# One shared-expert group moved from ahead of the routed experts to behind them, and the additions dealt out anew

**Profiler page.** One profiled execution on the slowest core, in us unless ns is written; L12 is line 12 of the kernel. 1 busy time (PEld: TensorE's weight loads), 2 busy tenths in 40 slices (PEclk: granted clock), 3 DMA queues, 4 the chain that ended last, 5 costly groups with the idle time before them and its releaser, 6 DMA issues.

```text
span 586.5 us, 11244 instructions
## 1 busy us (share of the span) xinstructions
PE 534.6 (91%) x3362; PEld 473.4 (81%) x3362; DVE 429.2 (73%) x1137; ACT 319.5 (54%) x696; POOL 268.3 (46%) x579
## 2 busy tenths in 40 slices
PE   6999999988999973499999998999999999998984
PEld 5886899987689972388888886888888888887864
DVE  6879989588997849857776446666666666665796
ACT  2649997264999723244454323555555555554321
POOL 4157500055550005277777503676677666665000
PEclk9979999988999995789999998999999999999998
DMA  8999000000000009422222301333333333331995
GB/s 261 339 319 68 2 1 2 1 2 0 2 1 1 1 1 361 191 106 93 100 93 102 111 10 47 109 104 109 102 110 101 108 104 110 101 101 64 318 356 187
DMA packets 57401, 63.03 MB, mean 107 GB/s; under 512 B 15008, under 2 KB 50720, under 8 KB 57344
## 3 DMA queue, kind: packets, MB, share of 16 engines
q1 hardware_dynamic: 48944, 43.74, 26.4%
q0 software_dynamic: 6480, 17.90, 8.0%
q10 hardware_dynamic: 1920, 0.67, 0.5%
HBM read 30.65 MB, written 31.65 MB: 106 GB/s over the span
## 4 chain that ended last, share of the span: by engine, by line
PE 55%; DVE 4%; issue 1%; ACT 1%; POOL 1%; DVEq 0%; ACTq 0%
PE bank L1472 16%; PE bank L1473 16%; PE bank L1474 16%; PE bank L1554 3%; PE bank L1570 3%; PE bank L1481 1%; POOL sw_lo L1130 1%; DVE YG L1375 1%; DVE h_lo L1404 0%; DVE X L1385 0%; DVE XN L1266 0%; DVE hf L1394 0%; DVE X L1367 0%; ACT h_hi L1198 0%; DVEq L911 0%
## 5 line engine op out<-in xcount | busy, mean ns | idle before, releaser
L1174 POOL DMA_INDIRECT token_out<-YS,to_row x71 | 71.7, 1010 | 53.4 <-DVE back L1441 50.1
L1137 POOL DMA_INDIRECT slots_in<-X,slot x64 | 68.1, 1064 | 31.3 <-issue 19.2
L896 PE MATMUL a_bank<-VO,E_hi 128*128 128x266 f32 x272 | 78.7, 289 | 3.2 <-DVE E_lo L690 3.2
L900 PE MATMUL a_bank<-VO,E_lo 128*128 128x266 f32 x272 | 77.7, 286 | 0.0
L898 PE MATMUL a_bank<-VO,E_hi 128*128 128x264 f32 x272 | 77.6, 285 | 0.0
L1430 DVE TENSOR_TENSOR hr<-bank,sr 128x256 f32<-128x256 f32 x71 | 30.1, 424 | 60.9 <-ACT sr L1229 60.9
L1472 PE MATMUL bank<-W_hi,XST_hi 128*128 x142 | 62.3, 439 | 0.5 <-DVE XST_lo L1446 0.5
L1229 ACT ACTIVATE sr<-bank 128x256 f32<-128x256 f32 x71 | 27.3, 385 | 64.5 <-PE bank L1474 64.5
L1472 PE MATMUL bank<-XT_hi,sw_hi 128*128 128x512 f32 x128 | 52.6, 411 | 8.2 <-POOL sw_lo L1130 6.5
L1474 PE MATMUL bank<-W_hi,XST_lo 128*128 x142 | 57.1, 402 | 0.0
L1473 PE MATMUL bank<-W_lo,XST_hi 128*128 x142 | 56.8, 400 | 0.0
(11 more groups left out here) (240 smaller groups left out, 1618.4 us busy)
## 6 DMA issues: line engine op xcount, KB each, us to landing
XS<-slots_in SPq DMA_DIRECT2D x71, 131.0 KB, 2.1
slots_in<-blank SPq DMA_DIRECT2D x7, 1179.0 KB, 14.8
YG<-token_out SPq DMA_DIRECT2D x16, 512.0 KB, 8.9
W_raw<-in_wT_dram SPq DMA_DIRECT2D x8, 768.0 KB, 13.0
X<-in_x_dram SPq DMA_DIRECT2D x8, 512.0 KB, 7.8
out_dram<-X SPq DMA_DIRECT2D x32, 128.0 KB, 3.0
token_out<-YS,to_row POOLq DMA_INDIRECT x71, 2.4
slots_in<-blank SPq DMA_DIRECT2D x1, 1048.0 KB, 14.4
```

The lines of the kernel that those rows point to most:

```text
L896: pe.matmul(O_ps[Q % 2][j][:, 0:XW + 2], E_hi[:, n % NE, cols], VO[:, kt, 0:XW + 2], start=(kt == 0), stop=False)
L900: mm = pe.matmul(O_ps[Q % 2][j][:, 0:XW + 2], E_lo[:, n % NE, cols], VO[:, kt, 0:XW + 2], start=False, stop=(kt == qt))
L1137: pool.indirect_dma_start(out=xs, out_offset=bass.IndirectOffsetOnAxis(ap=slot[k][:, t:t + 1], axis=0), in_=X[:, t, 0:RW], in_offset=None) ...
L1174: pool.indirect_dma_start(out=ys, out_offset=bass.IndirectOffsetOnAxis(ap=to_row[:, i:i + 1], axis=0), in_=YS[:, i % NYS, :], in_offset=No ...
```

**Timings so far.**

| what | us |
|---|---|
| time, median of 3 runs (lowest, highest) | 589.49 (588.95, 589.92) |
| the profiled execution: its time | 588.32 |
| its span | 586.5 |
| first and last scatter into the slots issued | 245.62, 331.96 |
| TensorE starts the last outputs ahead of the experts, after a wait for h_lo of | 350.12, 0.80 |
| VectorE normalises the first group behind the experts | 537.01 |
| TensorE starts the first products behind the experts | 541.18 |
| TensorE busy, 545 to 560 of 15 us; 560 to 580 of 20 us | 15.00; 15.12 |
| VectorE busy, 550 to 570 of 20 us | 19.07 |
| TensorE starts the last four tiles' outputs, after a wait for h_lo of | 579.66, 2.42 |
| VectorE: one hf or h_lo of 128x512; four normalisations; two XT_lo; two additions | 0.69; 1.38; 1.28; 1.28 |

**Computes.**

```python
x = L0_attn_x                                   # (2, 2048, 256) f32
x = x + attn(layernorm(x), ...)                 # causal softmax over negative distances
x = x + ffn(layernorm(x), ...)

def ffn(xt, ...):                               # 4096 tokens of 256
    scores = softmax(xt @ gate_w.T)
    _, idx = top_k(scores + gate_bias, 2)       # two of eight experts for each token
    weights = take_along_axis(scores, idx, axis=1)
    for e in range(8):
        gate_e = sum(where(idx == e, weights, 0.0), axis=1)
        h = silu(xt @ w1[e].T) * (xt @ w3[e].T)
        y = y + gate_e[:, None] * (h @ w2[e].T)
    z = silu(xt @ sw1.T) * (xt @ sw3.T) @ sw2.T # the shared expert, all tokens
    return y + z
```

**Patch.** HALF goes from 6 to 5: five shared groups (20 chunks) stand ahead of the experts and three (12 chunks) behind them. The tables that say after which chunk of the last stage a group's rows are added have one group for each chunk, from the fourth chunk to the eleventh; before, they began at the second of eight chunks, and the fifth (pairs) and the sixth (sums) had two groups in one go. The sum of the last group stays behind the last chunk.

```diff
@@ -1054,7 +1054,7 @@
         N_XTL = KC
-        HALF = 6
+        HALF = 5
 
         def place(G):
 
@@ -1062,11 +1062,11 @@
         def group_to_add(n):
 
-            return {2: [0], 3: [1], 4: [2], 5: [3, 4], 6: [5], 7: [6]}.get(n - MC * HALF, [])
+            return {4: [0], 5: [1], 6: [2], 7: [3], 8: [4], 9: [5], 10: [6]}.get(n - MC * HALF, [])
 
         def pairs_to_add(n):
 
-            return {1: [0], 2: [1], 3: [2], 4: [3, 4], 5: [5], 6: [6], 7: [7]}.get(n - MC * HALF, [])
+            return {3: [0], 4: [1], 5: [2], 6: [3], 7: [4], 8: [5], 9: [6], 10: [7]}.get(n - MC * HALF, [])
```

**Effect.** New time over old: 0.9973, so close to no change.

| | us, median (lowest to highest) |
|---|---|
| before, 20 runs | 589.46 (586.01 to 590.57) |
| after, 20 runs | 587.31 (585.51 to 589.49) |
| ratio | 0.9973, 95% interval 0.9961 to 0.9986 |
| the profiled execution of after: time, span | 588.70, 586.9 |

The change makes the kernel 0.27% faster, 1.6 us of 589.46 by the ratio, with 0.8 to 2.3 us as its interval (the medians themselves lie 2.15 us apart).

A forecast was written before the change was run, and what follows sets the result against it. TensorE was taken to set the pace around the change. Its terms, 17.6 us added behind the experts, 15.7 gained ahead and 2.9 saved behind, gave -1.0 us: 588.5 us, between 586.8 and 590.4.

The forecast's parts named there:

- The part ahead of the experts: TensorE's front stage: one 17.6 us shared group fewer, so the experts start and end about 15.7 us earlier.
- a wait for the last scatter: Ahead of the experts: first slot rows land at about 336.7, VectorE wants them at 334.86; some 1.9 us come back.
- No lower clock: At the wait ahead of the experts: it is short, so no lower clock was charged for it.
- Behind the experts 2.9 us were to be saved: Last stage: additions cause about 4.1 of 4.9 us of TensorE waits; one group per chunk saves about 2.9 us.
- the unavoidable last wait of 0.80: TensorE's wait for the last h_lo at the end of the front half, where nothing is added: 0.80 us.
- 1.2 us of waits: Behind the experts: waits left for chunks that run over because VectorE also normalises or adds shared sums, 1.2 us.
- 2.4 us of additions: Per chunk behind the experts: said to fit beside 1.9 us for hf, h_lo and hand-over in 4.2 us of TensorE.
- The sum was -1.0 us, 588.5: Whole kernel: 17.6 - 15.7 - 2.9 = -1.0 us, a small gain, 588.5 us.
- The way to the other side: Chunks with a third VectorE task run over and the gap ahead of the experts grows: about 591.5 us; slower had 0.17.
- 1.5 us of lateness at each of three groups: Behind the experts: chunks with a third VectorE task run over, lateness carried through the group, 1.5 us at three groups.

**Why the prediction was right.**

The main cause of the measured gain is that the additions of the routed rows no longer hold TensorE up. With six groups ahead they crowd into seven of the last eight chunks, the very last among them, and TensorE waited 4.9 us for VectorE behind the experts (1.56, 0.90 and 2.42). With five ahead, one group for each chunk and none in the last, it waits 1.3 (0.36, 0.16 and 0.81). The move of the group gives the chunks for that, and costs something by itself. Three runs show both sides. With five groups ahead but the additions crowded as before the kernel took 592.36 us, 3.1 more than before by the ratio. With the additions cut to two columns of 256 (most of the routed sums are then missing from the output), the kernel with six groups ahead took 584.17 us and that with five 586.80, so the move costs 2.6 us (2.2 by the ratios) where there is nothing to deal out. Whether another order of the additions would have gained with six groups ahead, without the move, was not tested.

- **The part ahead of the experts was expected to become 17.6 us shorter and to get 1.9 of them back as a wait for the last scatter.** The mechanism held: with the scatters put off by 7.57 us the changed kernel took 596.01 us, 8.2 us more by the ratio to before, and with the same edit the kernel before took 589.49 (ratio 1.0011, 0.9985 to 1.0036). The size was too small. In the profiles of the two kernels 2.06 us came back. Three executions with six groups ahead (the kernel before, that with shortened additions and that with late scatters) took 130.79, 129.73 and 129.78 us from the first shared transposes to the first of the experts, 130.10 on average, and three with five groups (the changed kernel, that with crowded additions and that with shortened ones) took 115.25, 115.78 and 115.48, 115.50 on average. That is 14.6 us less, and 3.0 of 17.6 came back. Of these, 2.4 are the wait itself: TensorE stood idle ahead of its first expert transposes for 4.87, 3.60 and 3.31 us, and for 1.53 in each of the three with six groups. The three of six differ by 1.06 us, so this term was forecast from one execution where it varies by a microsecond.
- **No lower clock was charged for the gap.** Nearly right. In the changed kernel the granted clock falls to 0.50, which is 1.2 GHz of 2.4, from 339 to 342 us, behind 4.87 us of idle, and it is 0.58 from 342 to 345. But it fell to 0.50 before too, from 356 to 359 us, behind shorter waits:

```profile
356.00:359.00 3.00, 3.00 (x9) 2.31 (x9) 1.32 (x5) 0.77 (x2) 0.61 (x5) 0.50 0.34 86
```

  That is the row of the kernel before (the busy time of PE, PEld, DVE, ACT and POOL, each with its count, then the granted clock, the DMA share and GB/s), and this the one of the changed kernel:

```profile
339.00:342.00 3.00, 2.37 (x7) 1.51 (x8) 2.27 (x11) 0.77 (x2) 1.73 (x11) 0.50 0.38 95
```

  From the first expert transposes to the first XN behind, the changed kernel took 0.40 us more. Over the executions with a gap of up to 6 us the difference is smaller: 184.06, 183.57, 183.70 and 183.77 us with five groups against 183.66, 183.69 and 183.59 with six, 0.1 us on average. Behind the gap of 10.96 us, with the scatters put off by the long delay, the granted clock was 0.50 until 354 us and the experts took 185.03. The Trainium skill ("TensorE: Matmul & The Clock Gate", Part 1) says that the throttled state is the default and that activity releases it; both traces agree: the granted clock is 0.96 again from 359 us in the one and 1.00 from 345 us in the other, in both behind the first products of the experts (354.78 and 340.88).
- **Behind the experts 2.9 us were to be saved.** It was 3.43 in the profiles. The sum took the unavoidable last wait of 0.80 off the 4.9 and then left 1.2 us of waits as well, which already held it. What is left came out at 1.33 us in all, 0.81 of them that last wait; 4.88 less 1.33 is 3.55, close to the 3.43. The chunk was forecast too full as well: 2.4 us of additions and 1.9 for hf, h_lo and their hand-over make 4.3, which does not fit into 4.2. Measured were 3.68, as the additions stand where VectorE otherwise idles for 0.70 us ahead of h_lo. The mechanism was confirmed by the shortened additions, which took 4.07 us off the stage of the kernel before.
- **The sum was -1.0 us, 588.5.** Measured was -1.6 by the ratio (-0.8 to -2.3) and 587.31 us. Two terms were off in opposite directions: the wait ahead of the experts was forecast about 1 us too small and the saving behind them 0.5 to 1.0 too small, so that the sum came close is in part luck. The stages of the two profiles give -0.97. With averages over the profiled executions it is -0.8: 3.0 come back ahead of the experts, 0.1 in them, and behind them 3.9 are saved (63.66, 63.68 and 63.69 us in three executions of the changed stage, against 17.60 added to 49.49 and 50.46 in two of the old one). The 50.46 holds what the forecast left out, the clock of the last twelve matmuls. Behind their wait of 2.42 us they ran 0.21 us apart at a low clock in two of the three executions that have this wait (with the additions crowded behind five groups, and in the kernel before with late scatters), which costs about 1 us; the profiled execution of before is the third, where they ran 0.12 apart. Where the wait was 0.8 us they ran 0.12 apart every time. How often the last matmuls run slow over all runs, and the rest of the difference from 0.8 to 1.6 us, stay open: runs of one kernel lie 4 us apart.
- **The way to the other side** was a gap of 3 us ahead of the experts together with 1.5 us of lateness at each of three groups, 591.5 us. The gap did come (3.0 us lost on average, with VectorE idle for 3.68, 2.40 and 2.12 us). The lateness did not, as VectorE was late once by 0.36 us and once by 0.16.

**What to carry to other kernels.**

Ahead of moving work past a stage, look for what ends second there: here the first slot rows had landed 15.8 us before they were wanted, and a group of 17.6 us moved used up all of that and 2 to 3 us more. A move that costs by itself can pay through the room it gives another engine, so judge both together and test them apart. When one engine is at 19.07 of 20 us busy between the chunks of another, where its extra work stands among the chunks decides who waits; one unit for each chunk, and none ahead of the last, was worth 4.7 us here (592.36 against 587.31 us, by the ratios), more than the 3 us that the room cost.

**What the hardware showed that was not expected.**

The same program spends a different time between the routing and the experts from one execution to the next. In the stretch from the first transposes of XN to the first outputs, which no edit touched, it took 25.20 us in the profile of before (222.56 to 247.76), 24.90 in that of after, and 25.52 and 25.53 in two of the experiments; TensorE's wait for the first h_lo was 8.2 us in four of the eight profiles and 8.8 to 9.1 in the other four. The granted clock between 250 and 255 us was 0.66 in the profile of before and 0.76 in that of after. With six groups ahead this moves the start of the experts. With five it does so less, since the experts wait for a chain of 64 scatters on GpSimd. In the three executions with five groups and scatters that were not delayed, TensorE came to its last outputs ahead of the experts 108.69, 110.48 and 110.47 us after the first transposes, 1.8 us apart, while the last scatter was issued after 109.78, 109.92 and 109.90 and the experts began only 0.53 apart. With six groups the experts begin 3.2 us after the last outputs each time, and the three lie 1.06 us apart.

A scatter put off by a delay also showed how little small memsets cost: 24 of 128x32 took 1.5 us together (256.24 to 257.75), while 24 of 128x256, each waiting for the one ahead of it, took 8.83 us.
